# Cross-attention stage of a four-block layer: a new order of the slot, the maximum turned a slot before its use, and the stacks kept as row images in memory

## The diff under test

- The list of each engine is put in another order. TensorE weighs both units of the batch before together, and the second unit's transposed scores move into the next slot. The value projection moves two slots ahead and into the output's bank (four buffers of values instead of two); the turned output and the routing logits move from the projection's bank to the inputs' bank.
- The maximum is split into its two bf16 parts on VectorE before the turn. TensorE turns both at once at the end of the slot, and ScalarE copies them at the start of the next slot and starts two transfers itself, each for one row group.
- The stacks lie in memory as images of 48 rows, for each pair of batches: the stores write the third row group too (three transfers for each projection instead of one), and a pair is read with four transfers of whole images and one for the mask instead of sixteen. The query stack's two zero rows are no longer read; the mask row is zeroed in the key stack, by a transfer, between the two sets of scores.
- The weights and biases of the projections are loaded in a permuted order, in more pieces (24 transfers instead of 11), in the preparation.

The diff, cut to its core:

```diff
@@ -144,7 +144,7 @@
     return mm
 
 
-AHEAD_LOAD, AHEAD_STATS, AHEAD_TURN = 7, 6, 5
+AHEAD_LOAD, AHEAD_STATS, AHEAD_TURN, AHEAD_V = 7, 6, 5, 2
 
...
             def write_stage(s, which, at):
-                sp.wait_ge(sl, s + 4)
-                sp.dma_start(K.stacked[which, at.buf].rearrange("(m p) l k -> p m (l k)", p=P),
-                             stg[:, :, :, :].rearrange("p m l k -> p m (l k)")
-                             ).then_inc(wrote, 16)
-
-            def read_stack(s, which, at):
-                stack = (qst, kst)[which]
-                source = K.stacked[which, at.buf].rearrange("(b t d) l k -> l t d b k", t=2, d=DH)
-                sp.wait_ge(wrote, 16 * (s + 4))
+                sp.wait_ge(sl, s + 5)
+                for i, part in enumerate(((0, 0, 1), (0, 1, 0))[which]):
+                    to = K.stacked[which, bass.ds(at.pair, 1), :, i * DH:(i + 1) * DH, :]
+                    sp.dma_start(to.rearrange("o t d (b x) -> (o t) (d b) x", x=2 * PT),
+                                 stg[:, part].rearrange("p m k -> p (m k)")).then_inc(wrote, 16)
+
+            def read_stacks(s, at):
+                sp.wait_ge(wrote, 16 * WRITES * (s + 4))
                 if not first(at.pair, 2):
                     sp.wait_ge(stmm, 4 * at.pair - 4)
-                for tt in range(2):
-                    base = 64 * tt
-                    for i, part in enumerate(((0, 0, 1), (0, 1, 0))[which]):
-                        sp.dma_start(stack[base + i * DH:base + (i + 1) * DH, at.buf, :, :], source[part, tt]
-                                     ).then_inc(stl[at.buf], 16)
-                    if which == 0:
-                        sp.dma_start(stack[base + ROWS:base + ROWS + 2, at.buf, :, :].rearrange("p b k -> p (b k)"),
-                                     K.zero_rows).then_inc(stl[at.buf], 16)
-                    else:
-                        sp.dma_start(stack[base + ROWS + 2:base + ROWS + 3, at.buf, :, :],
-                                     bass.AP(tensor=K.mask_rows.tensor, offset=at.b * P,
-                                             ap=[[0, 1], [0, NB], [1, PT]])).then_inc(stl[at.buf], 16)
+                for which, stack in enumerate((qst, kst)):
+                    for tt in range(2):
+                        source = K.stacked[which, bass.ds(at.pair, 1), tt, :, :]
+                        sp.dma_start(stack[64 * tt:64 * tt + ROWS, at.buf, :, :].rearrange("r b k -> r (b k)"),
+                                     source.rearrange("o r x -> (o r) x")).then_inc(stl[at.buf], 16)
+                sp.dma_start(kst[ROWS:ROWS + 65:64, at.buf, :, :],
+                             bass.AP(tensor=K.mask_rows.tensor, offset=at.pair * PT, ap=[[0, 2], [0, NB], [1, PT]])
+                             ).then_inc(stl[at.buf], 16)
+
+            def drop_mask(at):
+                sp.wait_ge(smm, 2 * at.b + 2)
+                sp.dma_start(kst[ROWS:ROWS + 65:64, at.buf, :, at.half * P:(at.half + 1) * P], zrow[:, :, :]
+                             ).then_inc(negd[at.half], 16)
 
...
-            def place_max(at):
-                sp.wait_ge(nlo, at.b + 1)
-                for tt in range(2):
-                    for l in range(2):
-                        at_row = 64 * tt + ROWS + l
-                        sp.dma_start(qst[at_row:at_row + 1, at.buf, :, at.half * P:(at.half + 1) * P],
-                                     nm[tt * NB:(tt + 1) * NB, l, :]).then_inc(negd[at.half], 16)
-
             for s, r, j in slots(sp, n):
                 which, at = projection(s, r, j)
-                if inside(at.b, n):
-                    write_stage(s, which, at)
-                    read_stack(s, which, at)
+                if r % 2 == 0 and inside(s + 2, n):
+                    read_stacks(s, Batch(r, j, 2))
                 if inside(s + AHEAD_LOAD, n):
                     load(Batch(r, j, AHEAD_LOAD))
                 if inside(s + 1, n):
-                    place_max(Batch(r, j, 1))
+                    drop_mask(Batch(r, j, 1))
+                if inside(at.b, n):
+                    write_stage(s, which, at)
             sp.wait_ge(zeroed, 16 * n)
 
...
+            def scores(at, u):
+                if u == 0:
+                    pe.wait_ge(stl[at.buf], 16 * READS * (at.quad + 1))
+                if not first(at.b, 1) or u:
+                    pe.wait_ge(maxs, 2 * at.b + u)
+                for i in range(NB // 2):
+                    for tt in range(2):
+                        rows = slice(64 * tt, 64 * tt + ROWS + 1)
+                        cols = slice(at.half * P, (at.half + 1) * P)
+                        blk = u * (NB // 2) + i
+                        mm = pe.matmul(sbank[:, tt * 512 + i * P:tt * 512 + (i + 1) * P], qst[rows, at.buf, blk, cols],
+                                       kst[rows, at.buf, blk, cols], start=True, stop=True)
+                mm.then_inc(smm, 1)
+
...
+            def project_v(s, r, at):
+                pe.wait_ge(xlo, at.b + 1)
+                if not first(s - 2, 0):
+                    pe.wait_ge(xress, s - 1)
+                elif not first(at.b, 1):
+                    pe.wait_ge(vzs, at.b)
+                k = 0
...
+            def turn_inputs(s, at):
+                pe.wait_ge(xhs, at.b + 1)
+                pe.wait_ge(ld[at.half], 32 * (at.pair + 1))
+                if not first(s, 0):
+                    pe.wait_ge(nms, s + 1)
+                elif not first(at.b, 1):
+                    pe.wait_ge(xlo, at.b)
+                for c in range(DC):
...
+            def turn_t(s, b):
+                pe.wait_ge(ts, b + 1)
+                if inside(s + AHEAD_TURN, n):
+                    pe.wait_ge(xlo, s + AHEAD_TURN + 1)
+                elif inside(s, n):
+                    pe.wait_ge(nms, s + 1)
+                else:
+                    pe.wait_ge(lgs, b)
+                for c in range(DC):
+                    mm = pe.transpose(fbank[:, c * P:(c + 1) * P], t[:, c * P:(c + 1) * P], K.ident[:, :])
+                mm.then_inc(ttm, 1)
...
+            def turn_max(s, b):
+                pe.wait_ge(nlo, b + 1)
+                if inside(s - 2, n):
+                    pe.wait_ge(lgs, s - 1)
+                else:
+                    pe.wait_ge(xlo, s + AHEAD_TURN + 1)
+                pe.matmul(fbank[0:2 * H, 0:P], parts[:, :, :, :].rearrange("p t l b -> p (t l b)"), identb[:, :],
+                          start=True, stop=True).then_inc(ngm, 1)
+
             for s, r, j in slots(pe, n):
                 which, at = projection(s, r, j)
+                if inside(s + 1, n):
+                    scores(Batch(r, j, 1), 0)
+                if inside(s - 1, n):
+                    scores_turned(Batch(r, j, -1), 1)
+                if inside(s + AHEAD_V, n):
+                    project_v(s, r, Batch(r, j, AHEAD_V))
+                if inside(s + AHEAD_TURN, n):
+                    turn_inputs(s, Batch(r, j, AHEAD_TURN))
+                if inside(s - 1, n):
+                    weigh(Batch(r, j, -1), 0, (r - 1) % 4)
+                    weigh(Batch(r, j, -1), 1, (r - 1) % 4)
+                if inside(s + 1, n):
+                    scores(Batch(r, j, 1), 1)
+                if inside(s, n):
+                    scores_turned(Batch(r, j, 0), 0)
+                if inside(s - 2, n):
+                    turn_t(s, s - 2)
                 if inside(at.b, n):
                     project(s, which, at)
-                if inside(s + 1, n):
-                    scores(Batch(r, j, 1), 0)
-                if inside(s, n):
-                    scores_turned(Batch(r, j, 0), 0)
-                if inside(s - 1, n):
-                    weigh(Batch(r, j, -1), 1)
-                if inside(s + 1, n):
-                    project_v(s, Batch(r, j, 1))
-                    scores(Batch(r, j, 1), 1)
-                if inside(s, n):
-                    scores_turned(Batch(r, j, 0), 1)
-                if inside(s - 2, n):
-                    turn_t(s)
-                if inside(s + AHEAD_TURN, n):
-                    turn_inputs(s, Batch(r, j, AHEAD_TURN))
-                if inside(s, n):
-                    weigh(Batch(r, j, 0), 0)
                 if inside(s - 2, n):
                     route(s - 2)
+                if inside(s - 1, n):
+                    out_project(s, s - 1)
                 if inside(s + 1, n):
                     turn_max(s, s + 1)
-                if inside(s - 1, n):
-                    out_project(s - 1)
 
         @block.scalar
...
+            def max_out(at):
+                act.wait_ge(ngm, at.b + 1)
+                if not first(at.b, 1):
+                    act.wait_ge(negd[1 - at.half], 16 * NEGS * (at.pair if at.half == 0 else at.pair + 1))
+                act.activation(nm[:, :], fbank[0:2 * H, 0:P], ACT.Copy).then_inc(nms, 1)
+
+            def place_max(at):
+                act.wait_ge(nms, at.b + 1)
+                for tt in range(2):
+                    base = 64 * tt + ROWS + 1
```

(231 more changed lines are left out.)

107 lines of the change are left out of this document (31 added, 76 removed).

## The computation

```python
x = x + tanh(g_xattn[0]) * attention(layernorm(x), ctx, mask)      # 16 heads of 16, softmax over 128 keys
x = x + tanh(g_ffn[0])   * experts(layernorm(x))                   # 8 experts, one each row, capacity 1.25
x = x + tanh(g_xattn[1]) * delays(layernorm(x), ctx)               # correlation by FFT, top 9 delays
x = x + tanh(g_ffn[1])   * ternary_ffn(layernorm(x))

def attention(Q, KV, mask):
    q, k, v = heads(Q @ Wq.T + bq), heads(KV @ Wk.T + bk), heads(KV @ Wv.T + bv)
    scores = where(mask == 0, -1e9, q @ k.T / sqrt(16))
    return merge(softmax(scores) @ v) @ Wo.T + bo
```

## The kernel as it stood

| | us |
|---|---|
| median of 3 runs (lowest, highest) | 3969.83 (3965.7, 3970.92) |
| the profiled execution, its own time | 3964.3 |
| its span in the profile | 3962.6 |
| PE busy in the span | 3214.8 (81%) |
| DVE busy | 2321.8 (59%) |
| ACT busy | 1733.9 (44%) |
| POOL busy | 1052.5 (27%) |

### One profiled run, no edit

One profiled execution on the slowest core, in us unless ns is written; L12 is line 12 of the kernel. 1 busy time (PEld: TensorE's weight loads), 2 busy tenths in 40 slices (PEclk: granted clock), 3 DMA queues, 4 the chain that ended last, 5 costly groups with the idle time before them and its releaser, 6 DMA issues. The chain is left out here.

```text
span 3962.6 us, 92047 instructions
## 1 busy us (share of the span) xinstructions
PE 3214.8 (81%) x29474; PEld 2235.2 (56%) x29654; DVE 2321.8 (59%) x4949; ACT 1733.9 (44%) x3399; POOL 1052.5 (27%) x1862
## 2 busy tenths in 40 slices
PE   4777777777777777411999999999799799999998
PEld 3555555555555555211666666666466597655665
DVE  4666666666666666530333333333577434999998
ACT  2444444444444443154222222222355334888886
POOL 2111111111111111176011111100577560333333
PEclk8998989898898989655999999999899899999999
DMA  3222222222222222133111111110233253000000
GB/s 91 88 91 90 93 91 89 89 92 91 88 93 87 91 87 83 36 113 109 53 69 69 69 64 69 58 48 37 87 107 107 82 151 80 28 26 27 31 26 32
DMA packets 322272, 298.35 MB, mean 75 GB/s; under 512 B 47524, under 2 KB 299303, under 8 KB 322215
## 3 DMA queue, kind: packets, MB, share of 16 engines
q1 hardware_dynamic: 300358, 228.41, 18.7%
q0 software_dynamic: 16096, 48.25, 3.9%
q10 hardware_dynamic: 5760, 20.97, 1.3%
HBM read 187.20 MB, written 109.22 MB: 75 GB/s over the span
## 5 line engine op out<-in xcount | busy, mean ns | idle before, releaser
L1247 DVE SCALAR_TENSOR_TENSOR d_hT<-d_hb,d_hT 128x512 bf16<-128x512 f32 x320 | 219.7, 691 | 551.0 <-ACT d_hT L1217 551.0
L1168 PE MATMUL d_hb<-d_tT,d_w 128*128 128x512 bf16 x1820 | 447.5, 381 | 38.6 <-DVE d_hT L1247 30.3
L1180 PE MATMUL d_yb<-d_w,d_hT 128*128 128x256 bf16 x3840 | 458.4, 273 | 0.0
L622 ACT ACTIVATE a_pT<-a_st,a_maddT 128x1024 f32<-128x1024 f32 x256 | 285.3, 1115 | 357.2 <-PE a_st L497 357.2
L1217 ACT ACTIVATE d_hT<-d_hb 128x512 bf16<-128x512 f32 x320 | 190.7, 597 | 556.9 <-PE d_hb L1168 554.8
L1180 PEld LDWEIGHTS d_yb<-d_w,d_hT 128*128 128x128 bf16 x3840 | 375.7, 98 | 94.7
L497 PE MATMUL a_st<-a_qst,a_kst 50*128 50x128 bf16 x2048 | 117.3, 242 | 288.6 <-DMA a_qst<-a_nm 288.6
L706 DVE TENSOR_REDUCE a_negm<-a_s 128x8 f32<-128x1024 f32 x256 | 311.6, 1217 | 4.9 <-PE a_s L483 4.9
L1168 PEld LDWEIGHTS d_hb<-d_tT,d_w 128*128 128x128 bf16 x1920 | 185.2, 98 | 220.1 <-DVE d_hT L1247 49.5
L714 DVE RECIPROCAL a_coT<-a_pv 128x256 f32<-128x256 f32 x128 | 224.8, 1756 | 97.4 <-PE a_pv L514 96.6
L1831 PE MATMUL h_bank<-h_wp,h_hT 128*128 128x256 bf16 x2048 | 265.1, 273 | 0.7 <-DVE h_hT L2010 0.7
(11 more groups left out here) (292 smaller groups left out, 6740.4 us busy)
## 6 DMA issues: line engine op xcount, KB each, us to landing
stacked<-a_stg SPq DMA_DIRECT2D x128, 256.0 KB, 2.2
a_qst<-stacked SPq DMA_DIRECT2D x384, 64.0 KB
a_kst<-stacked SPq DMA_DIRECT2D x384, 64.0 KB
d_rows<-disp SPq DMA_DIRECT2D x41, 512.0 KB, 3.2
disp<-a_zeros SPq DMA_DIRECT2D x128, 160.0 KB, 2.0
eout<-d_ys ACTq DMA_DIRECT2D x40, 512.0 KB
xres<-x SPq DMA_DIRECT2D x128, 128.0 KB, 2.1
a_cin<-ctx SPq DMA_DIRECT2D x128, 128.0 KB, 2.1
```

The lines of the kernel that those rows point to most:

```text
L622: act.activation(pT[:, u].rearrange("p t i k -> p (t i k)"), stbank[:, :], ACT.Exp, bias=maddT[:, bass.ds(b, 1)]).then_inc(exps, 1)
L1168: mm = pe.matmul(bank[:, 0:G], w1[:, ep, wp, c * FF + f * P:c * FF + (f + 1) * P], tT[:, tp, c, :], start=k == 0, stop=k == 5)
L1180: mm = pe.matmul(yb[s][:, 0:D], hT[:, f % RING, hp, s * P:(s + 1) * P], w2[:, ep, wp, f * D:(f + 1) * D], start=f == 0 and hp == 0 and wp ...
L1247: dve.scalar_tensor_tensor(hT[:, f % RING, 1, :], hb[f % 2][:, 0:G], 0.0, hT[:, f % RING, 0, :], ALU.max, ALU.subtract).then_inc(hl, 1)
```

## A guess before measuring

With the maximum's wait gone, TensorE, VectorE or a ring of about 10 us was to bound an attention slot at 10.0 us: 2.24 us saved times about 128 slots, 287 us, less some 10 us for preparation, giving 3695 us, range 3615 to 3800.

## Measured

New time over old: 1.0776, so slower.

| | before | after |
|---|---|---|
| median, us (lowest to highest, 4 runs each) | 3968.32 (3965.7 to 3970.92) | 4275.92 (4273.77 to 4279.28) |
| ratio, 95% interval | | 1.0776 (1.0757 to 1.0795) |
| span of the profiled execution, us | 3962.6 | 4272.3 |

The account below looks back on a forecast made before the run.

Parts of the forecast that it names:

- the maximum's wait: TensorE's stop in each attention slot before the transposed scores, until the maximum returns from the stack: 2.2 us, forecast to go entirely.
- 10.0 us for a slot: Attention loop: forecast length of a slot after the change, instead of 12.24 us, saving 2.24 us in each of about 128.
- the way to the slower side: Attention loop: 48-row images miss the next slot's scores, TensorE stops 2.5 us there, about 4000 us; slower had chance 0.04.
- the 9.35 reckoned with: Attention slot: TensorE's busy time in us, which with some small gaps was one candidate for the next bound.
- The ring: Attention slot: third limit, from maximum's pieces through turn, ScalarE's copy and transfers, exponents, copies, context to second maximum; about 10 us.
- The preparation: Before the attention loop: longer loading, with more and smaller loads, was to give back some 10 us.

## Looking back

### Why the prediction was wrong

The forecast was 3695 us, in a range of 3615 to 3800; the change took 4275.92 us.

**The main cause of the loss is how the store of the stacks is described.** The changed kernel writes its three store transfers to a destination of (2, 64, 512), the two row groups outermost and apart in memory. They run on about two of the sixteen transfer engines (0.14 of them busy, 46 GB/s) and land 8.8 us after the last issue, where the store of before landed in 2.2. With the outermost dimension made 64 by cutting each transfer in two, and nothing else changed, the kernel took 3884.49 us instead of 4275.92. With the same three transfers, spread by letting the row groups alternate, it took 3698.82 us instead of 4270.56 (ScalarE's normalisation last in both). The Trainium skill states this rule (DMA: Bandwidth & Descriptors, section "Why a DMA increments its semaphore by 16 and not by 1"): the number of engines is the largest up to 16 that divides the slowest dimension, not counting those of size one, of both sides, as the instruction carries it. By that rule the store gets two engines, and the trace agrees with its 0.14 of sixteen.

**How the slow store becomes the slot.** There is one staging buffer, so ScalarE may not write the next projection before the store has landed (114 us of waiting from 300 to 1500 us), and SyncE may not read a pair's images before that either (8.5 us in each pair). From the first issue of that read to the scores it is another 6.4 us (830.19 to 836.60), and as much, 6.5 us, in the kernel with three spread transfers (806.44 to 812.92): the read is not what became slow. The first scores of a pair wait 6.8 us. A slot went from 12.2 to 14.5 us, 289 us over the stage, and the first maximum from 59.0 to 82.5 us.

**The step that failed.** The forecast took the maximum's wait, 2.2 us a slot, out of the slot and asked what compute or ring would bound it next; the stacks' trip through memory stood in no term of the sum. So it gave 10.0 us for a slot where 14.5 was measured. The trip was named as the way to the slower side, with a stop of 2.5 us and about 4000 us, and being slower at all was given a chance of 0.04. The mechanism was that one. Its size was wrong: 6.8 us in a pair, and the stop of the staging buffer besides. No time for the store's landing was worked out, although its new description stood in the diff; it is 8.8 us.

**What held, and how far.** Most of the 2.2 us did go: TensorE's wait for the maximum fell from 215.4 to 39.7 us in 1200 us, 0.5 us in a slot. The slot of 10.0 us can be reached, too: with the store spread in three transfers and the normalisation moved it is 10.06 us, and the time is 3698.82 us beside the 3695 forecast. That this comes so close is in part luck. It is not the change as written; TensorE is busy 8.75 us in that slot and not the 9.35 reckoned with, and 0.65 us of it is the wait for the images, which the forecast put at nothing. Which limit holds it was not tested.

**The ring that was drawn too short.** One limit of the forecast was a ring, a chain of steps that closes on itself in the next slot, of about 10 us over ScalarE's copies, exponents, VectorE's context and second maximum. It left out that ScalarE's list holds the normalisation, which waits for VectorE's statistics and GpSimd, ahead of the first exponents. With the store spread in six transfers ScalarE waited 3.1 us there in each slot, and the slot was 11.6 us. Moving it took that wait away but only 15.5 us of the time (3884.49 to 3868.96): six issues hold SyncE for 4.1 us, and the images came late again, 3.2 us in a pair. With three issues, 2.2 us, that wait is 1.3 us in a pair, and 170 us came off (3868.96 to 3698.82). What three spread transfers give with the normalisation in its old place was not run, so how much of the 10.06 us is owed to the move, and whether the store alone would have reached it, stays open.

**The preparation.** It was put at 10 us. With the store spread in three, the first maximum comes 9.5 us later than before (68.5 against 59.0 us), which agrees, though the filling of the new pipeline is in it as well.

### What to carry to other kernels

When a change rewrites a transfer, read the new description from its outermost dimension inwards before taking over the old landing time: the same bytes took 8.8 us with 2 outermost and about 2 with 64. The busy share of the transfer engines over a stretch in which one transfer is alone tells it at once: 0.14 of sixteen is two engines. When a wait is removed, walk the other way around each loop as well, here store, landing, read and scores, because the longest trip left sets the slot, and cutting a transfer to spread it can give back in issue time what it gains.

### What was not expected of the hardware

A store that is confined to two transfer engines moved 46 GB/s, 21 GB/s for each busy engine; nothing in the number of bytes or in the queue tells of it. An outermost 2 does not always do it: in one run two halves that adjoin in memory, described as (2, 64), landed in 1.8 us at 148 GB/s. Six issues of 64 rows took SyncE 4.1 to 4.2 us and three of 128 rows 2.0 to 2.3 us. After TensorE had stood still for 5 to 6 us, its granted clock was 0.50 (1.2 of 2.4 GHz) and the first eight scores took 0.61 us instead of 0.40; over the steady part the clock was 0.78 instead of 0.90.
